# A two-layer graph network on one core: the node work of layer one cut into 19 steps and interleaved with the edge gathers

**Trace summary.** One profiled execution on the slowest core, in us unless ns is written; L12 is line 12 of the kernel. 1 busy time (PEld: TensorE's weight loads), 2 busy tenths in 40 slices (PEclk: granted clock), 3 DMA queues, 4 the chain that ended last, 5 costly groups with the idle time before them and its releaser, 6 DMA issues. The chain is left out here.

```text
span 6741.0 us, 69901 instructions
## 1 busy us (share of the span) xinstructions
PE 4203.0 (62%) x19053; PEld 3236.3 (48%) x19053; DVE 3593.5 (53%) x8065; ACT 2688.8 (40%) x6037; POOL 3962.9 (59%) x4471
## 2 busy tenths in 40 slices
PE   1555664555555455555548667767777777777798
PEld 1444453333333333333336455555555555655576
DVE  4555896444444444444449545544444544444478
ACT  0111113333333333333325455555555555555567
POOL 2444786666666666666652356656665655665633
PEclk9777777767777777777769899999999999899999
DMA  2111001333333333333364422222222222222222
GB/s 80 48 49 47 13 6 53 109 107 112 111 105 111 111 109 109 111 111 107 101 83 133 131 83 84 85 85 84 84 85 83 86 84 82 85 85 84 85 72 89
DMA packets 309563, 586.91 MB, mean 87 GB/s; under 512 B 70582, under 2 KB 199698, under 8 KB 309150
## 3 DMA queue, kind: packets, MB, share of 16 engines
q0 software_dynamic: 164560, 444.24, 23.6%
q1 hardware_dynamic: 144622, 138.17, 6.7%
HBM read 512.18 MB, written 71.57 MB: 87 GB/s over the span
## 5 line engine op out<-in xcount | busy, mean ns | idle before, releaser
L658 POOL DMA_INDIRECT arena<-d_p,tabS x1664 | 1572.7, 945 | 1059.3 <-DVE arena L1551 590.0
L641 POOL DMA_INDIRECT arena<-d_t,tabD x1664 | 1572.6, 945 | 809.3 <-issue 462.8
L1015 PE MATMUL ps<-arena 128*128 128x256 f32 x3328 | 1156.8, 514 | 1152.2 <-DVE big L1451 891.8
L1015 PEld LDWEIGHTS ps<-arena 128*128 128x128 f32 x3328 | 832.6, 260 | 1454.7 <-DVE big L1451 1045.4
L818 ACT ACTIVATE arena<-arena,tabE 128x256 f32<-128x256 f32 x1664 | 707.1, 496 | 1393.5 <-DMA arena<-d_t,tabD 1307.6
L1551 DVE TENSOR_TENSOR arena<-arena,ps 128x512 f32<-128x512 f32 x832 | 534.6, 684 | 1176.5 <-remote 944.3
L1071 PE MATMUL ps<-big,tabE 128*128 x3328 | 835.5, 396 | 249.9 <-DVE arena L1551 241.5
L1539 DVE SCALAR_TENSOR_TENSOR big<-big,tabK,ps 128x256 f32 x1664 | 797.3, 479 | 185.9 <-DVE big L1539 8.1
L1063 PE MATMUL ps<-arena 128*128 128x256 f32 x3328 | 880.4, 413 | 1.7 <-DVE big L1539 1.7
L1446 DVE TENSOR_TENSOR arena<-ps,tabE 128x512 f32<-128x512 f32 x416 | 287.0, 690 | 1091.3 <-remote 831.3
L1071 PEld LDWEIGHTS ps<-big,tabE 128*128 128x128 f32 x3328 | 646.8, 198 | 396.7 <-issue 306.7
(11 more groups left out here) (239 smaller groups left out, 4437.0 us busy)
## 6 DMA issues: line engine op xcount, KB each, us to landing
arena<-d_t,tabD POOLq DMA_INDIRECT x1664
arena<-d_p,tabS POOLq DMA_INDIRECT x1664
arena<-in_xT_dram SPq DMA_DIRECT2D x96, 256.0 KB
d_t<-arena SPq DMA_DIRECT2D x49, 256.0 KB, 2.2
d_xp<-arena SPq DMA_DIRECT2D x49, 256.0 KB
arena<-d_xp SPq DMA_DIRECT2D x49, 256.0 KB, 3.0
d_x<-arena SPq DMA_DIRECT2D x49, 256.0 KB, 3.3
d_p<-arena SPq DMA_DIRECT2D x49, 256.0 KB, 3.4
```

The lines of the kernel that those rows point to most:

```text
L641: e.indirect_dma_start(out=GB[g][:, k, :], out_offset=None, in_=d_t, in_offset=bass.IndirectOffsetOnAxis(ap=tabD[:, j, k:k + 1], axis=0)). ...
L658: e.indirect_dma_start(out=G1[j % 8][:, k, :], out_offset=None, in_=d_p, in_offset=bass.IndirectOffsetOnAxis(ap=tabS[:, j, k:k + 1], axis= ...
L1015: m = e.matmul(PS[4 + 2 * q + k // 2][:, (k % 2) * 256:(k % 2) * 256 + 256], OH[q][:, k, :], GB[(g - 1) % 4][:, k, :], start=True, stop=True)
```

**Old kernel.**

- median of 3 runs: 6746.35 us (6740.35 to 6753.32)
- the profiled execution: 6742.83 us, span 6741.0 us
- busy over the span: PE 62%, DVE 53%, ACT 40%, POOL 59%
- gathers of layer one, L641 (POOL): 1664, 945 ns each
- gathers of layer two, L658 (POOL): 1664, 945 ns each
- granted TensorE clock, mean: 0.832 of full speed

**Task.**

```python
x = _layernorm(x + L0(x, src, dst, edge_weight, ...))
x = _layernorm(x + L1(x, (src, dst), W_msg, W_upd, ...))

# L0
feat = relu(einsum('nd,ohdk->ohnk', feat_in, W) + b)
feat_self, feat_nei = feat
att_s = leaky(einsum('hnk,hk->hn', feat_self, a_self))
att_n = leaky(einsum('hnk,hk->hn', feat_nei, a_neigh))
edge_w = (att_s[:, row] + att_n[:, col]) * adj_vals
agg = segment_sum(edge_w[..., None] * feat_nei[:, col, :], row, N)
feat = stack([feat_self, agg])
feat = (feat - mean) * scale * rsqrt(var + 1e-9) + offset

# L1
messages = relu(concat([x[row], x[col]]) @ W_msg + b_msg)
aggregated = segment_sum(messages, col, N)
h = relu(concat([x, aggregated]) @ W_upd + b_upd)
out = layernorm(h) * gamma + beta
```

**Modification.** The separate dense part goes away. Its work on each pair of tiles (`node`, with its transfers) is cut into 19 steps, and the steps of pair p are placed in the programs of SP, PE, ACT and DVE behind the groups `FIRST_B[p]` to `FIRST_B[p] + 18`, one step for each group; `FIRST_B` counts 33 chunks of 128 edges for a pair, and a margin. At most three pairs are under way at once. A check in the preparation sets the flag of the slow general path if the edges of a tile lie further back than those group numbers allow. `own` becomes 12 steps of the same kind, no longer overlapped through indices of three pairs but through the group number. The addition of `offset` moves from GpSimd behind the gathers to VectorE in `own` (`d_of`). Buffers shrink: two instead of four `X1`, one `XN`, `XT1` and `PB` instead of two, three instead of four `X0` and `XT0B`, one PSUM bank for the transposes and both products of a pair. The diff, cut:

```diff
-def merged(part, edge):
-
-    def body(j, g, i):
-        p = part(j, g, i)
-        for q in range(8):
-            edge(j * 8 + q, q % 4, j * 2 + q // 4)
-            for f in p[q]:
-                f()
-    return body
+def owned(g):
+
+    for j in (g // 8 - 1, g // 8):
+        if 0 <= j < NP and g - 8 * j < 12:
+            yield j, g - 8 * j
+
+
+FIRST_B = [-(-(33 * p + 45) // 4) + 1 for p in range(NP)]
+B_STEPS = 19
+E_END = FIRST_B[NP - 1] + B_STEPS
+
+
+def dense(g):
+
+    for p in range(NP):
+        if 0 <= g - FIRST_B[p] < B_STEPS:
+            yield p, g - FIRST_B[p]
+
...
-        XT0B = [take(2, 256) for _ in range(4)]
-        X0 = [take(2, 256) for _ in range(4)]
+        XT0B = [take(2, 256) for _ in range(3)]
+        X0 = [take(2, 256) for _ in range(3)]
         US = take(2, 128)
-        SQ0 = [take(2, 128) for _ in range(2)]
-
+        SQ0 = take(2, 128)
+
+        X1 = [take(2, 256) for _ in range(2)]
+        XN = take(2, 256)
+        XT1 = take(4, 128)
+        PB = take(2, 256)
+        YB, VV, XC1, SQ1, Z1 = (take(2, 128) for _ in range(5))
 
         def FS(j):
 
-            return q2(PS[1 + j % 3][:, 0:256])
+            return q2(PS[1 + j % 2][:, 0:256])
 
         def SD(j):
 
-            return PS[1 + j % 3][:, 256:264]
+            return PS[1 + j % 2][:, 256:264]
         iotaP = PS[0][:, 0:128]
 
         def so(g, a, n):
 
             return PS[0][:, 128 + 80 * (g % 4) + a:128 + 80 * (g % 4) + a + n]
 
...
+            for g in range(E_END):
+                for j, o in owned(g):
+                    if o == 0 and j + 2 < NP:
+                        columns(j + 2)
+                    if o == 5:
+                        waitn(e, f"d_st{j % 3}", 16 * (j // 3))
+                        if j < NP - 1:
+                            e.dma_start(X0[j % 3], pair(x, j)).then_inc(S(f"d_in{j % 3}"), 16)
+                        else:
+                            e.dma_start(X0[j % 3][:, 0, :], x[j * 256:j * 256 + 128, :]).then_inc(S(f"d_in{j % 3}"), 16)
+                            e.dma_start(X0[j % 3][0:LASTR, 1, :], x[j * 256 + 128:N, :]).then_inc(S(f"d_in{j % 3}"), 16)
+                    if o == 11:
+                        waitn(e, "d_x", j + 1)
+                        e.dma_start(pair(d_xp, j), X0[j % 3]).then_inc(S(f"d_st{j % 3}"), 16)
+                for p, o in dense(g):
+                    if o == 0:
+                        waitn(e, f"d_st{p % 3}", 16 * (p // 3 + 1))
+                        waitn(e, "b_nm", 2 * (p - 1))
+                        e.dma_start(X1[p % 2], pair(d_xp, p)).then_inc(S(f"b_in{p % 2}"), 16)
+                    if o == 13:
+                        waitn(e, "b_nm", 2 * (p + 1))
+                        e.dma_start(pair(d_x1, p), XN).then_inc(S("b_s1"), 16)
+                    if o == 17:
+                        waitn(e, "b_pq", 2 * p + 1)
+                        e.dma_start(pair(d_p, p), PB).then_inc(S("b_s3"), 16)
             stored_b(e)
...
-            def dense1(j, g, i):
-                if not done(j, NP, 1):
-                    q = (g - 1) % 4
-                    waitn(e, f"b_in{q}", 16 * uses(i, g, 1, 4))
-                    e.tensor_tensor(X1[q], X1[q], bc2(ofb[:, :]), ALU.add).then_inc(S("b_xo"), 1)
-            drive(e, NP + 1, 4, dense1, tail=2)
...
-            drive(e, NG // 8, 4, merged(own, edge0), tail=4)
-            edge0(NG, 0, NG // 4)
-            e.wait_ge(S("e_acc"), 4 * NG)
-            for g in range(4):
...
+            def node(p, o):
+                if o == 3:
+                    waitn(e, "b_rv", p)
+                    waitn(e, "b_xc", p + 1)
+                    e.activation(SQ1, XC1, ACT.Square).then_inc(S("b_s2"), 1)
+                if o == 5:
+                    waitn(e, "b_var", p + 1)
+                    e.activation(sb2(p, 64, 8), sb2(p, 56, 8), ACT.Sqrt).then_inc(S("b_sq"), 1)
+                if o == 10:
+                    waitn(e, "b_v2", p + 1)
+                    e.activation(sb2(p, 100, 2), sb2(p, 98, 2), ACT.Sqrt).then_inc(S("b_sr"), 1)
+                if o == 12:
+                    waitn(e, "b_s1", 16 * p)
+                    waitn(e, "b_tr", p)
+                    waitn(e, "b_rn", p + 1)
                     for b in range(2):
-                        e.activation(XN[1 - h][:, b, :], X1[(g - 3) % 4][:, b, :], ACT.Identity,
-                                     bias=sm(g - 3, 104 + b, 1), scale=sm(g - 3, 102 + b, 1)).then_inc(S("b_nm"), 1)
-            drive(e, NP + 5, 4, densb, head=2, tail=6)
+                        e.activation(XN[:, b, :], X1[p % 2][:, b, :], ACT.Identity,
+                                     bias=sb2(p, 104 + b, 1), scale=sb2(p, 102 + b, 1)).then_inc(S("b_nm"), 1)
+                if o == 14:
+                    waitn(e, "b_mm", 2 * p)
+                    waitn(e, "b_tr", p + 1)
+                    e.activation(XT1, q4(PS[3][:, :]), ACT.Copy).then_inc(S("b_xt"), 1)
+                if o == 16:
+                    waitn(e, "b_s3", 16 * p)
+                    waitn(e, "b_mm", 2 * p + 1)
+                    e.activation(PB, q2(PS[3][:, :]), ACT.Copy).then_inc(S("b_pq"), 1)
+                if o == 18:
+                    waitn(e, "b_mm", 2 * p + 2)
+                    e.activation(big[:, 2 * p + 1:2 * p + 3, :], q2(PS[3][:, :]), ACT.Copy).then_inc(S("b_pq"), 1)
+            for g in range(E_END):
+                if g <= NG:
+                    edge0(g, g % 4, g // 4)
+                for j, o in owned(g):
+                    own(j, o)
+                for p, o in dense(g):
+                    node(p, o)
             stored_b(e)
...
+            def node(p, o):
+                if o == 13:
+                    waitn(e, "b_pq", 2 * p)
+                    waitn(e, "b_xt", p)
+                    waitn(e, "b_nm", 2 * (p + 1))
+                    for b in range(2):
+                        for k in range(2):
+                            m = e.transpose(PS[3][:, (2 * b + k) * 128:(2 * b + k + 1) * 128], XN[:, b, k * 128:(k + 1) * 128], ident)
+                    m.then_inc(S("b_tr"), 1)
+                if o in (15, 17):
+                    n = (o - 15) // 2
+                    waitn(e, "b_xt", p + 1)
+                    waitn(e, "b_pq", 2 * p + n)
+                    for b in range(2):
+                        v = PS[3][:, b * 256:b * 256 + 256]
+                        for k in range(2):
+                            m = e.matmul(v, XT1[:, 2 * b + k, :], wm[:, k, n * 256:n * 256 + 256], start=(k == 0), stop=(n == k == 1))
+                        if n == 0:
+                            m = bias(v, 1)
+                    m.then_inc(S("b_mm"), 1)
...
+            T1(e.tensor_scalar(fsl[:, 0:NT], c[:, C_IO:C_IO + NT], -16.5, -28.5, ALU.mult, ALU.add))
+            T1(e.tensor_tensor(fsl[:, 0:NT], fsl[:, 0:NT], a[:, 0:NT], ALU.add))
+            T1(e.tensor_reduce(ovE, fsl[:, 0:NT], AX.X, ALU.max))
+            T1(e.tensor_scalar(ovE, ovE, 0.0, None, ALU.is_gt))
+            T1(e.tensor_tensor(flg[:, :], flg[:, :], ovE, ALU.add))
...
                 if p2:
+                    if j > FIRST_B[NP - 1]:
+                        waitn(e, "b_v", NP)
                     for k in range(4):
                         waitn(e, "e_acc", (j - 2) * 4 + k)
                         e.tensor_tensor(big[:, ts[k] + 1, :], big[:, ts[k] + 1, :],
                                         PS[4 + 2 * (g % 2) + k // 2][:, (k % 2) * 256:(k % 2) * 256 + 256], ALU.add)\
                          .then_inc(S("e_acc"), 1)
-            drive(e, NG // 8, 4, merged(own, edge0), tail=4)
-            for j in (NG, NG + 1):
-                edge0(j, j % 4, j // 4)
...
+                if o == 9:
+                    waitn(e, f"d_in{j % 3}", 16 * (j // 3 + 1) + (16 if j == NP - 1 else 0))
+                    e.tensor_tensor(X0[j % 3], X0[j % 3], bc2(ofb[:, :]), ALU.add).then_inc(S("d_of"), 1)
+                    waitn(e, "d_z", j + 1)
...
+            def node(p, o):
+                acc = big[:, 2 * p + 1:2 * p + 3, :]
+                if o == 0:
+                    waitn(e, "e_acc", min(33 * (p + 1) + 12, 4 * NG))
+                    waitn(e, "d_as", p + 1)
+                    waitn(e, "b_x", p)
+                    e.tensor_tensor(h4(YB), h4(acc[:, :, 0:128]), ats[:, 2 * p:2 * p + 2, :].unsqueeze(3).to_broadcast(hb), ALU.mult)\
+                     .then_inc(S("b_y"), 1)
+                    waitn(e, "b_xc", p)
+                    waitn(e, "b_y", p + 1)
+                    e.tensor_tensor(VV, YB, acc[:, :, 128:256], ALU.add).then_inc(S("b_v"), 1)
+                if o == 1:
+                    waitn(e, "b_v", p + 1)
+                    e.tensor_reduce(bh(sb2(p, 32, 8)), h4(VV), AX.X, ALU.add).then_inc(S("b_hs"), 1)
+                if o == 2:
+                    waitn(e, "b_hs", p + 1)
+                    e.tensor_scalar(sb2(p, 40, 8), sb2(p, 32, 8), 1.0 / 32, None, ALU.mult).then_inc(S("b_me"), 1)
+                    waitn(e, "b_z", p)
```

(202 more changed lines are left out.)

118 lines of the change are left out of this document (8 added, 110 removed).

**Forecast.** The prediction took the gathers, with their wait for a free buffer, to set the edge stage's pace, and no compute engine to bound it. It summed 6746 - 291 (gap) + 62 (loss in the edge stage) = 6517 us, range 6450 to 6605.

**After the run.** Change in run time: -3.9%.

The changed kernel takes 6478.33 us (median of 8 runs, 6466.42 to 6488.94), the kernel before 6740.75 us (median of 8): a ratio of 0.9608, 95% interval 0.9597 to 0.9620, or 262 us less. The profiled execution took 6473.12 us, with a span of 6471.5 us.

The account below looks back on a forecast made before the run.

Parts of the forecast that it names:

- The main cause: Between layer one's last gather and layer two's first: the dense part stands alone, and about 290 us leave the path.
- The gap: From layer one's last gather to layer two's first: 331 us before, of which about 290 us leave the path.
- 20 and 20: After layer one's last gather: some 20 us to the last add, another 20 us for the last pair's remaining steps and store.
- No compute engine bounds the edge stage: Edge stage: in 1000 us PE is busy 514 us, DVE 465, ACT 314; the dense part lifts DVE to 58%, PE to 63%.
- the gathers set its pace: Edge stage: gathers of 1.25 us each, 5.0 us a group, plus a wait for a free buffer of 0.81 us a group.
- The reason given for little loss: End of the edge stage, where `own` has run out: the wait is no shorter, 17.9 us over 21 groups, 0.85.
- The loss: Edge stage with the dense part's work added: 0.15 us a group, 62 us over 416 groups.
- The way to slower: Edge stage: in-order engines pass waits to gathers, buffer wait grows 0.9 us a group, 374 us, time 6830 us; slower 0.05.

**Why the prediction was right, and which of its terms was off.**

The forecast was 6517 us (6450 to 6605), from 6746 less 291 plus 62; the time is 6478.33 us.

The main cause is the one it named. Before, the dense part of layer one's nodes stood alone between the last gather of layer one and the first one of layer two; now its steps run between the gather groups, and that gap fell from 327.7 to 38.5 us in the profiled executions, 289.2 us less (291.0 on another chip). The span fell by 269.5 us. With the same steps put behind the edge stage instead, the gap was 655.6 us and the kernel 4.9% slower than before; so it is the overlap that gains, not the new form of the work, which by itself took twice as long as the old.

1. *The gap, forecast as 331 us shrinking to some 40.* It measured 327.7 and 38.5. The 331 was read from a gather that was not the last one, the third before it, and the 20 us from there to the last addition from one that was not the last either. The 38.5 us are 24.7 us from the last gather to the end of the last addition (23.7 in the kernel before) and 13.8 us for the last pair's remaining steps and store, where 20 and 20 were put.

2. *No compute engine bounds the edge stage; the gathers set its pace, with a wait for a free buffer of 0.81 us a group.* That VectorE has room is shown: 576 further VectorE operations of 0.417 us, 240 us, in the same steps moved the ratio from 0.9608 (0.9629 on another chip) to 0.9623, less than the interval. The wait is 0.81 us a group afterwards too, although ScalarE, TensorE and VectorE have 139, 151 and 266 us more to do in the stage. That the gathers set the pace does not hold: made 21.6 us shorter in all, they left the stage as long as it was. What a group of gathers pauses for is TensorE's signal that its buffer is free, and that signal came late already in the kernel before. Here are the matmuls that free a buffer, the VectorE operation that waits for the same signal, and the gather:

```profile
1149.52 1.97 PE L1015 MATMUL ps<-arena 128*128 128x256 f32 x8 [1.29 <-issue]
...
1164.89 0.69 DVE L1446 TENSOR_TENSOR arena<-ps,tabE 128x512 f32<-128x512 f32 x1 [5.37 <-remote]
1165.13 0.95 POOL L641 DMA_INDIRECT arena<-d_t,tabD  x1 [3.75 <-remote]
```

The gather starts 0.24 us behind the VectorE operation, and so does every one of the 133 groups that paused in the kernel before. The matmuls are recorded as over 13.6 us earlier, a median of 10.5 us over these pauses. The profile models the ends of matmuls, so TensorE may have been at work meanwhile, and its recorded busy time does not show that it has room. What holds the signal back no run shows.

3. *The reason given for little loss: at the end of the stage, without `own`, the wait was no shorter.* It pointed the right way. It was a weak argument all the same, since the last 21 groups also have another peculiarity: over the last 13 of them ScalarE's scaling starts every 5.9 to 6.9 us, paced by the landing of the rows, while the gathers are issued faster. Three of these starts in the kernel before:

```profile
3495.62 1.71 ACT L818 ACTIVATE arena<-arena,tabE 128x256 f32<-128x256 f32 x4 [4.66 <-DMA arena<-d_t,tabD]
...
3502.29 1.70 ACT L818 ACTIVATE arena<-arena,tabE 128x256 f32<-128x256 f32 x4 [4.96 <-DMA arena<-d_t,tabD]
...
3509.00 1.70 ACT L818 ACTIVATE arena<-arena,tabE 128x256 f32<-128x256 f32 x4 [5.01 <-DMA arena<-d_t,tabD]
```

A run that adds work to the stage, like the one with 576 more VectorE operations, is the better evidence.

4. *The loss, estimated at 0.15 us a group or 62 us.* This is the term that was mis-sized: 26.2 us, 0.06 us a group (31.7 us on another chip). The estimate had no row behind it; that the loss came out smaller and not larger is luck. It makes up 36 us of the 39 us between 6517 and 6478. Layer two gave back a further 5 to 7 us, which was not forecast and was not looked into.

5. *The way to slower: the in-order engines pass their waits on to the gathers.* They do come later to the rows: scaling starts 1.8 us (median) behind the last issue of its group before, 5.4 us after. A buffer is wanted back only four groups later, and four issues take 5.0 us a group, so most of this delay ends in slack, but not all of it. One case in the kernel after:

```profile
1507.39 0.60 ACT L841 ACTIVATE arena<-ps 128x512 f32<-128x512 f32 x1 [14.49 <-remote]
...
1507.88 1.69 ACT L802 ACTIVATE arena<-arena,tabE 128x256 f32<-128x256 f32 x4
...
1509.72 3.49 PE L1031 MATMUL ps<-arena 128*128 128x256 f32 x8 [13.22 <-DVE big L1397]
...
1513.48 0.95 POOL L651 DMA_INDIRECT arena<-d_t,tabD  x1 [1.12 <-PE ps L1031]
```

ScalarE stood 14.49 us in front of a step of the dense part, scaled its rows 13.3 us behind their last gather, and the gather that wants this buffer starts 0.27 us behind the matmuls on them. Of the 141 pauses ahead of a group, 23 end in this way, 31.9 of 330 us; in the kernel before none does (on another chip 41 pauses and 50.9 us, before the change one and 1.4 us). So this way to slower is real, at about a tenth of the 374 us that the prediction gave it. The other pauses shrank at the same time (298.3 us against 328.6), so the sum did not show it.

*What the 26 us are.* In the trace they look settled: the gathers themselves took 26.5 us more (961 ns for 945), and the wait for buffers had not moved. That reading was wrong. With the seven VectorE operations a pair that hold up gathers given a PSUM input, the gathers went back to 945 ns, and the stage stayed at 2420.9 us against 2419.1: the wait for buffers had grown by 26.3 us. Nor is it VectorE's time, by point 2. The three more transfers of 256 KB a pair, the work of TensorE and ScalarE and their waits on each other were not tried apart; which of them costs the 26 to 32 us stays open. ScalarE's late scalings of point 5 are the likeliest, since their pauses are new and of that size, but no run takes them away.

**What to carry to other kernels.**

A stage in which the engines wait on each other can take up a later stage that needs only finished parts of its result: here 289 us of a stand-alone part became 26 to 32 us. The work was cut into steps, one behind each group of gathers; in-order engines stood in front of such steps all the same (ScalarE 234 us in 2100 before one of them), and no other cut was tried. What is left on the path is the tail of the last piece, 14 us here. A busy share of half does not say which engine the others wait for: look at what each pause ends with, and how long the recorded cause had been over. And when the time of one instruction group grows by as much as a stage does, that is not yet the cause: where the same engine also waits for a loop, a slower instruction may only take from its wait, and taking the slowdown away tells. Here the gathers were made shorter by 21.6 us in one run and longer by 11.5 us in another, and the stage followed neither.

**What the runs showed of the hardware that was not expected.**

A gather issued while VectorE reads two inputs from SBUF can be held up by that operation. Two timelines, the changed kernel first, then the kernel in which the second input lies in PSUM:

```profile
1194.43 0.69 DVE L1431 TENSOR_TENSOR arena<-arena,ofb 128x512 f32<-128x512 f32 x1
1194.51 1.43 POOL L651 DMA_INDIRECT arena<-d_t,tabD  x1 [0.30 <-issue]
```

```profile
1194.98 0.68 DVE L1432 TENSOR_TENSOR arena<-arena,ps 128x512 f32<-128x512 f32 x1
1195.05 0.94 POOL L651 DMA_INDIRECT arena<-d_t,tabD  x1 [0.30 <-issue]
```

In both, the gather starts 0.07 to 0.08 us behind the addition. With two SBUF inputs it takes 1.43 us, 0.48 us longer, with one input in PSUM 0.94 us. In the changed kernel's trace, 79 gathers take 1.0 us or more, and every one of them starts during such an operation. Not every gather that does so is longer: 123 start during one. Those that are longer are so by the time that the operation has left, less 0.13 us; those with less than that left are not, nor are the 11 that start within 0.03 us of the operation's own start.

The Trainium skill, "SBUF — State Buffer", section "Who interferes with whom", says that a VectorE instruction with two SBUF inputs contends with a GpSimd instruction that reads SBUF. The traces agree: 1433 ns at most for a gather, which reads its row numbers from `tabD`, against 963 ns when no such operation is about.
